# The einsum's 512-column matmuls read two weight slices in turns of 16 columns

### Which function is being tuned?

```python
def _L2_gnn_ref(h, adj, W1, W2, b):
    node = h @ W1                             # 3327 x 32
    hw = jnp.einsum('nc,kcf->nkf', h, W2)     # 32 products of 256 x 256
    x = jnp.einsum('nk,nkf->nf', node, hw)
    x = adj @ x
    x = x + node @ b
    return jax.nn.relu(x)
```

### What was edited?

The moving operand of the einsum's matmuls, two slices of 256 columns that lie side by side, was read as one run of 512 columns, and the PSUM bank was written the same way. Now the columns are taken as 16 of the first slice, 16 of the second, the next 16 of the first and so on, and each column is written to the place in the bank where it was before. The values, the number of matmuls and the semaphores stay.

```diff
+TURN = 16
+IN_TURN = [[TURN, F // TURN], [F, 2], [1, TURN]]
...
                             left = (H[:, t, 0:F], lo_of(t))
-                            cut_product(ein_bank(s, t)[:, :], lambda l, a: left[l][:, a * P:(a + 1) * P],
-                                        lambda r, a: (EHI, ELO)[r][s][:, a, :]).then_inc(ein_done, 1)
+                            into = bass.AP(ein_bank(s, t), 0, [[2 * F, P], *IN_TURN])
+                            cut_product(into, lambda l, a: left[l][:, a * P:(a + 1) * P],
+                                        lambda r, a: bass.AP((EHI, ELO)[r][s], a * 2 * F,
+                                                             [[C * 2 * F, P], *IN_TURN])).then_inc(ein_done, 1)
```

### What did one profiled run look like?

How to read it: one execution, slowest core, us unless ns; L and a number is a source line. 1 busy time by engine, 2 the same in 40 slices (tenths; PEclk the granted TensorE clock), 3 DMA queues, 4 the chain that set the end, 5 groups by cost and what they waited for, 6 DMA issues and landing times.

```text
span 2273.4 us, 42771 instructions
## 1 busy us (share of the span) xinstructions
PE 2241.7 (99%) x13827; PEld 1983.6 (87%) x13827; DVE 1698.6 (75%) x3397; ACT 879.2 (39%) x1147; POOL 261.8 (12%) x336
## 2 busy tenths in 40 slices
PE   8999999999999999999999999999999999999998
PEld 6899998999988888888888888888888888888887
DVE  6787878988876666666667666667777777778887
ACT  5444447777730000000003444444444444443332
POOL 5000002443400000000000000000000000002221
PEclk9999999999999999999999999999999999999999
DMA  3444443545410000000102545545455554556664
GB/s 138 145 150 150 150 150 122 168 163 174 141 49 19 10 19 10 19 19 10 70 0 79 183 172 170 183 168 169 163 177 170 173 169 162 178 168 219 218 210 135
DMA packets 63052, 292.18 MB, mean 129 GB/s; under 512 B 7264, under 2 KB 20608, under 8 KB 62848
## 3 DMA queue, kind: packets, MB, share of 16 engines
q1 hardware_dynamic: 52832, 282.03, 36.9%
q10 hardware_dynamic: 10144, 9.31, 1.2%
HBM read 284.49 MB, written 6.82 MB: 128 GB/s over the span
## 4 chain that ended last, share of the span: by engine, by line
PE 92%; DVE 2%; issue 1%; DMA 1%; ACT 1%; ACTq 0%; POOL 0%; POOLq 0%; DVEq 0%
PE bank L1398 30%; PE bank L1429 27%; PE bank L1440 20%; PE bank L1425 7%; PE bank L1426 7%; PE bank L1487 1%; DVE LO L953 1%; DMA adj_top<-X 1%; PE bank L1689 0%; PE bank L1461 0%; ACT H L675 0%; DMA SHIFT<-in_be 0%; DVE RAW L945 0%; PE bank L1653 0%; PE bank L1451 0%
## 5 line engine op out<-in xcount | busy, mean ns | idle before, releaser
L1398 PE MATMUL bank<-EHI,H 128*128 128x512 f32 x1664 | 521.9, 394 | 1.3 <-DVE ACC L1260 1.0
L1260 DVE SCALAR_TENSOR_TENSOR ACC<-bank,NODE,ACC 128x256 f32<-128x256 f32 x806 | 352.3, 479 | 179.7 <-PE bank L1398 165.1
L1398 PEld LDWEIGHTS bank<-EHI,H 128*128 128x128 f32 x1664 | 312.6, 188 | 75.7 <-issue 1.4
L1440 PE MATMUL bank<-H,LO 128*128 128x256 f32 (+1 forms) x2704 | 365.9, 285 | 0.0
L1440 PEld LDWEIGHTS bank<-H,LO 128*128 128x128 f32 x2704 | 341.9, 189 | 6.2
L584 ACT ACTIVATE HI<-RAW 128x1664 fp32r<-128x1664 f32 x156 | 248.6, 1594 | 231.3 <-PE bank L1429 134.4
L1429 PE MATMUL bank<-LOW_HIGH,HI 128*128 128x512 f32 x1352 | 333.2, 395 | 2.3 <-DVE LOW_HIGH L1083 2.3
L552 POOL TENSOR_TENSOR RSTD<-VE,HALF 128x1 f32 (+1 forms) x130 | 125.2, 963 | 1814.8 <-DVE VE L999 1814.8
L1429 PE MATMUL bank<-H,HI 128*128 128x512 f32 x1352 | 332.5, 395 | 0.7 <-DVE H L1083 0.7
L1425 PE MATMUL bank<-H,HI 128*128 128x258 f32 (+1 forms) x1326 | 327.3, 287 | 1.8 <-DVE H L1130 1.3
L1398 PE MATMUL bank<-ELO,H 128*128 128x512 f32 x832 | 327.6, 394 | 0.0
(11 more groups left out here) (177 smaller groups left out, 2544.0 us busy)
## 6 DMA issues: line engine op xcount, KB each, us to landing
RAW<-in_adjb SPq DMA_DIRECT2D x156, 832.0 KB, 4.4
RAWX<-in_adjb SPq DMA_DIRECT2D x52, 832.0 KB, 4.4
RAWY<-in_adjb SPq DMA_DIRECT2D x52, 832.0 KB, 4.5
RAWZ<-in_adjb SPq DMA_DIRECT2D x52, 832.0 KB, 4.4
EW<-in_e_w SPq DMA_DIRECT2D x16, 512.0 KB, 3.5
adj_top<-X ACTq DMA_DIRECT2D x26, 128.0 KB, 6.0
XL<-adj_top SPq DMA_DIRECT2D x26, 128.0 KB, 4.1
out<-XL ACTq DMA_DIRECT2D x26, 128.0 KB, 2.4
```

The source lines that it names most:

```text
L1260: nc.vector.scalar_tensor_tensor(out=ACC[:, t, :], in0=source, scalar=column(NODE[:, t, :], 2 * i + k), in1=ACC[:, t, :], op0=ALU.mult, op ...
L1398: mm = nc.tensor.matmul(psum, lhs(l, a), rhs(r, a), start=a == 0 and i == 0, stop=a == C - 1 and i == 2)
L1440: mm = nc.tensor.matmul(pacc[s][:, 0:w], LO[:, q, j * P:(j + 1) * P], H[:, b, 0:w] if p == LAYER0 else high_part(p, b), start=False, stop= ...
```

### How long did it take before?

| | us |
|---|---|
| time before, median of 3 | 2273.43 (2272.93 to 2273.44) |
| the profiled execution, its own time | 2275.19 |
| span of the profile | 2273.4 |
| TensorE busy (PE) | 2241.7 (99%) |
| VectorE busy (DVE) | 1698.6 (75%) |
| ScalarE busy (ACT) | 879.2 (39%) |
| share of the chain that ended last, TensorE | 92% |
| of this, line 1398 (`cut_product`) | 30% |

### Faster or slower?

Run time went up by 0.89%.

The changed kernel takes 2293.11 us (median of four runs, 2290.89 to 2296.04) against 2273.22 us before: a ratio of 1.0089, with a 95% interval of 1.0075 to 1.0104. It is slower by 19.9 us.

What follows compares the result with a forecast made beforehand. TensorE alone was taken to bound the einsum, so any change per matmul counts 2496 times; jumps taken as free gave 2272 us, range 2244 to 2290 us, with 27 us to win or 35 us to lose as alternatives.

Steps and rivals of the forecast that it cites:

- TensorE alone bounds the einsum: Layer 2's einsum: unbroken chain of waits on its matmuls from 659.8 to 1221.9 us; 2496 matmuls make about 578 us.
- I take a jump between runs of 64 bytes as free: Einsum matmuls in 32 runs of 16 columns: jumps cost nothing, so no change, 2272 us; within 0.2% had chance 0.40.
- The way to a slower kernel that the prediction named: Einsum matmuls: each of 31 jumps costs 0.45 ns, 35 us in all, 2308 us; slower by over 0.2% had chance 0.27.
- The hope for a faster kernel: Einsum matmuls: turns avoid a surplus, 27 us go, about 2246 us; faster by over 0.2% had chance 0.33.
- The 11 ns: Surplus in a 512-column einsum matmul, from 0.112 us per 256 columns against 0.107 us at one cycle a column.
- VectorE has room: VectorE's adding up of einsum results takes 2 x 0.479 us of each six matmuls' 1.39 us.

### Why was the prediction wrong?

The main cause: TensorE's own reading of the moving operand from SBUF is slower when the 512 columns come in runs of 16. With the reading alone in turns the kernel took 2291.98 us, with the writing alone in turns 2272.93 us, where the changed kernel takes 2293.11 and the one before 2273.22 us. One einsum matmul came every 0.2403 us in place of 0.2319 us; 2496 x 8.4 ns = 21.0 us covers the measured loss of 19.9 us.

- That TensorE alone bounds the einsum held. Its matmuls are one unbroken piece of the chain before and after, so each nanosecond in a matmul came out 2496 times in the time. The granted clock was 1.00, the 2.4 GHz level, in both.
- The step that failed is "I take a jump between runs of 64 bytes as free". It went from the next layer's matmuls, which read two runs of 256 columns (one jump) and are as fast as those with one run, to 32 runs of 16 columns (31 jumps). The observation was right, the step from it was not. Runs of 64 columns, read and written in turns, are free as well (2273.23 us). Read in turns, runs of 32 cost 4.4 ns in a matmul (2283.38 us), runs of 16 cost 8.4 ns and runs of 8 cost 11.5 ns (2300.50 us), each a mean over the matmuls.
- The way to a slower kernel that the prediction named, each of 31 jumps as dear as a column, 14 ns in a matmul and 2308 us, had the right place and sign but was too dear: 8.4 ns were measured, and no fixed price for a jump fits all four lengths.
- The hope for a faster kernel was that straight matmuls lose 11 ns to successive addresses in one half, and that turns avoid it. Nothing of that was won: writing in turns left a matmul at 0.2319 us, and with reading in turns of any length tried the mean was never shorter. The 11 ns rest on the einsum's 0.2315 us; by the next layer's matmuls alone (0.2323 less 0.1192 us for 256 columns) it would have been 13 ns, 32 us and about 2241 us, which changes nothing in the outcome.
- That VectorE has room held: its addition stayed at 479 ns, and it only waited 19 us longer for TensorE.

Why short runs are read more slowly is not settled. Not the place of the weight matrices EHI and ELO in SBUF (moved 32 bytes, so that each run fills one 64-byte block: 2292.71 us), not the 1024 bytes between the two slices (runs of 16 read with jumps over 64 bytes: 2292.08 us), and not how much the weight load reads beside it (32 of the 128 weight columns loaded, 2293.39 us, though each matmul of that run also made 32 rows of its tile in place of 128). Whether the jump in the addresses costs or the short inner run of the pattern is open too: a pattern of short runs without jumps is folded into one long run when the kernel is built.

The Trainium skill, page "SBUF — State Buffer", section "Door 1: The DMA port swizzle", gives SBUF lines of 16 bytes and says that at least two hits in a line are enough for full bandwidth. Runs of 64 bytes have four float32 in each of those lines, as the straight order has, so by that rule these turns would be free; the 8.4 ns in each matmul do not agree.

### What carries over to other kernels?

Keep the runs of a float32 moving operand long where TensorE sets the time: here 64 columns were free, 32 were not. The order in which a matmul writes its PSUM bank is a separate matter and was free at runs of 16, so where columns have to be interleaved, do it in the output's pattern or in the layout of the weights, not in the reading. An equal price in one pattern (two runs of 256) does not carry over to the same kind of pattern with runs of another length.

### What did the runs show of the hardware that was not expected?

The price grows far less than the number of jumps: 15, 31 and 63 jumps add 4.4, 8.4 and 11.5 ns to a matmul of 0.2319 us on average, and 7 add 0.1 ns.

The spread of the distances between straight matmuls is not noise: each place in the work has a distance of its own. The start times in the trace of before, with the mean taken over the groups for each of the 156 matmuls of a group, give means from 224 to 241 ns, while one place differs from group to group by only 0.7 ns (standard deviation). The pattern comes back 16 node tiles later, as here, in ns from each of a tile's six matmuls to the next:

```
tile  2: 241 236 234 232 231 232
tile  3: 232 232 238 232 236 234
tile 18: 241 236 234 232 231 232
tile 19: 233 232 238 232 236 233
```

Over all tiles that have a partner, the correlation is 0.95 at a distance of 16 tiles and -0.17 at 8. A tile of H is 516 columns of 4 bytes, 2064 bytes, and 16 of them are 129 x 256 bytes, so the same distance returns where the weight columns lie at the same place modulo 256 bytes. It suggests that the straight reading is held up by the weight load, depending on their addresses. This is a correlation: no run here tested it.

In turns of 16 most of this pattern is gone. The same means from the trace of the changed kernel, and those of a tile that was quick before:

```
before   tile  2: 241 236 234 232 231 232
changed  tile  2: 238 240 240 240 240 240
before   tile 10: 227 227 227 227 227 227
changed  tile 10: 240 239 242 239 240 239
```

Nine places in ten lie between 239 and 241 ns, where they lay between 226 and 237 before. So the 8.4 ns are a mean and not a price that each matmul pays: turns cost some 13 ns where the straight order was quick, and a place that took 241 ns before takes 238. Where the straight order was slow, turns cost nothing more, so the two delays do not simply add up. With 32 of the 128 weight columns loaded beside the turns, a matmul still came every 0.2402 us; what that load would do to the straight order is not known.
